# Attention scores kept in an SBUF ring; collected y, centring and skip moved to TensorE and ScalarE in the scan

### Which function is being tuned?

```python
# layer 0, for each image
theta, phi, g = conv1x1(x)                      # 128 x 3136 each
scores = einsum('bdn,bdm->bnm', theta, phi) * DI ** (-0.5)
p = softmax(scores, axis=-1)                    # over m
t = einsum('bdm,bnm->bdn', g, p)
x = batchnorm(conv1x1(t)) + x
# layer 1, for each image and each of 4 branches of 64 channels
xn = layernorm(x)                               # over the 256 channels
u = silu(depthwise_conv3x3(xi @ in_W) + conv_b) # 128 x 3136
for k in range(4):                              # four directions through the image
    delta = softplus(dt_W[k] @ dts + dt_b[k])
    h = h * exp(delta * A[k]) + (delta * u) * B # 16 states for each of 128 channels, step by step
    ys[k] = h . C + Ds[k] * u
y = ys[0] + ys[2] (reversed) + ys[1] + ys[3] (turned back)
out_branch = layernorm(y) @ out_W + skip_scale * xi
# then layernorm over 256 channels and a 256 x 256 projection
```

### What was edited?

In the attention every score tile is made once. ScalarE copies it from PSUM to a ring of 38 tiles in SBUF, VectorE keeps a running maximum, TensorE turns the maxima and spreads them, VectorE subtracts them 29 tiles later in place, ScalarE exponentiates in place one tile after that, TensorE weighs after 32 tiles, and GpSimd adds the denominators. The next image's theta and phi are made while the last tiles drain. All steps of an image are written out in one list. In the scan, the running sum of y is fed to PSUM through an identity matmul and copied out by ScalarE, centring is one matmul with a centring matrix, and the skip is a matmul; ScalarE copies their results. The norm and SiLU multiplications move from GpSimd to VectorE. The convolution of a chunk is split into two groups of three matmuls, and one matmul of the softplus sum (`neg_log`) becomes bfloat16 with three rows.

```diff
-NB = 5
 TWICE = NM * MT - L
+TILES = NC * NM
+MQ = CH // 4
+SUB_LAG, EX_LAG, AV_LAG = 29, 30, 32
+RING = 38
+STEPS = TILES + AV_LAG + 16
...
+            ring = sb("ring", [MT, RING, CH], scope=s)
+            tmax = sb("tmax", [MT, 2, CH], scope=s)
+            mcol = sb("mcol", [MQ, 4], scope=s)
+            acc = sb("acc", [MT, 2, CH], scope=s)
...
+            T = [pp[:, 3 + i, 0:CH] for i in (0, 1)]
+            MB, M0, M1 = (pp[:, i, 0:CH] for i in (5, 6, 7))
...
+            def slot(i):
+                return ring[:, i % RING, :]
+
+            def added(c, m):
+
+                return c * (NM - 1) + max(m, 1) - 1
+
+            def chained(i):
+
+                c, step = divmod(i - (NM - 1 + AV_LAG), NM)
+                return (c, step) if 0 <= c < NC else (None, None)
...
-                def scores_t(b, c, m):
-                    pe.wait_ge(ex, done(NM, b * NC + c, m - NB))
-                    pe.matmul(pp[0:MT, m % NB, 0:CH], ph[:, tile_at(m)], th[:, bass.ds(c * CH, CH)],
-                              start=True, stop=False)
-                    pe.matmul(pp[0:MT, m % NB, 0:CH], ones3[:], nrow[:, bass.ds(c * CH, CH)],
-                              start=False, stop=True).then_inc(st_mm, 1)
...
+                def scores(b, i):
+                    c, m = divmod(i, NM)
+                    pe.wait_ge(cp_s, done(TILES, b, i - 3))
+                    pe.matmul(pp[:, i % 3, 0:CH], ph[:, tile_at(m)], th[:, c * CH:(c + 1) * CH],
+                              start=True, stop=True).then_inc(qk_mm, 1)
...
+                def maxima_spread(b, c):
+                    g = b * NC + c
+                    pe.wait_ge(mc_s, done(1, g))
+                    pe.wait_ge(sub_s, done(TILES, b, c * NM - 1))
+                    for j in range(4):
+                        mm = pe.matmul(pp[:, 5, j * MQ:(j + 1) * MQ], mcol[:, j:j + 1].to_broadcast([MQ, P]),
+                                       ident[0:MQ, 0:MQ], start=True, stop=True)
+                    mm.then_inc(mb_mm, 1)
+
+                def weigh(b, i):
+                    c, m = divmod(i, NM)
+                    pe.wait_ge(ex, done(TILES, b, i))
                     if m == 0:
+                        pe.wait_ge(tr_s, done_two(b * NC + c - 2))
...
+                    pe.matmul(T[c % 2], gT[:, m, :], slot(i), start=(m == 0), stop=(m == NM - 1)).then_inc(av, 1)
...
+                    for i in range(STEPS):
+                        c, m = divmod(i, NM)
+                        if m == 2 and 0 < c <= NC:
+                            maxima_turned(b, c - 1)
+                        if i < TILES:
+                            scores(b, i)
+                        if 0 <= i - AV_LAG < TILES:
+                            weigh(b, i - AV_LAG)
+                        if m == 3 and 0 < c <= NC:
+                            maxima_spread(b, c - 1)
+                        if i == TILES:
+                            pe.wait_ge(a_load, 16 * b + 32)
+                            pe.wait_ge(cp_s, done(TILES, b, TILES - 1))
+                        if 0 <= i - TILES < 2 * NC:
+                            g = (b + 1) * NC + (i - TILES) // 2
+                            (phi if (i - TILES) % 2 else theta)(g, (i - TILES) // 2)
+                        c, step = chained(i)
+                        if c is not None:
+                            chain(b, c, step)
...
+                def keep(b, i):
+                    act.wait_ge(qk_mm, done(TILES, b, i))
+                    if i >= RING:
+                        act.wait_ge(av, done(TILES, b, i - RING))
+                        act.wait_ge(acc_s, done((NM - 1) * NC, b, added(*divmod(i - RING, NM))))
+                    act.copy(slot(i), pp[:, i % 3, 0:CH]).then_inc(cp_s, 1)
+
+                def exponential(b, i):
+                    act.wait_ge(sub_s, done(TILES, b, i))
+                    act.activation(slot(i), slot(i), ACT.Exp, scale=scale).then_inc(ex, 1)
...
+                    for i in range(STEPS):
+                        if 0 <= i - EX_LAG < TILES:
+                            exponential(b, i - EX_LAG)
+                        if i < TILES:
+                            keep(b, i)
+                        if 0 <= i - TILES < 2 * NC and (i - TILES) % 2 == 0:
+                            theta((b + 1) * NC + (i - TILES) // 2, (i - TILES) // 2)
+                        c, step = chained(i)
+                        if c is not None:
+                            chain(b, c, step)
...
+                def add(b, i):
+                    c, m = divmod(i, NM)
+                    pool.wait_ge(ex, done(TILES, b, i))
+                    at, n = own(m), (NM - 1) * NC
+                    if m == 1:
+                        pool.wait_ge(acc_s, done(n, b, added(c, 1) - 1))
+                        pool.wait_ge(den_mm, done_two(b * NC + c - 2))
+                        pool.tensor_tensor(acc[:, c % 2, :], slot(i - 1), slot(i), ALU.add).then_inc(acc_s, 1)
+                    elif m > 1:
+                        pool.wait_ge(acc_s, done(n, b, added(c, m - 1)))
+                        pool.tensor_tensor(acc[at, c % 2, :], acc[at, c % 2, :], ring[at, i % RING, :], ALU.add)\
+                            .then_inc(acc_s, 1)
...
+                def largest(b, i):
+                    c, m = divmod(i, NM)
+                    n = (NM - 1) * NC
+                    if m == 0:
+                        return
+                    dve.wait_ge(cp_s, done(TILES, b, i))
+                    if m == 1:
+                        dve.wait_ge(mt_mm, done_two(b * NC + c - 2))
+                        dve.tensor_tensor(tmax[:, c % 2, :], slot(i - 1), slot(i), ALU.max).then_inc(mx_s, 1)
+                    else:
+                        dve.wait_ge(mx_s, done(n, b, added(c, m - 1)))
+                        dve.tensor_tensor(tmax[:, c % 2, :], tmax[:, c % 2, :], slot(i), ALU.max).then_inc(mx_s, 1)
+
+                def maxima(g):
+                    dve.wait_ge(mt_mm, done_two(g))
+                    dve.wait_ge(mb_mm, done(1, g - 1))
+                    dve.tensor_reduce(mcol[:], pp[0:MQ, 7, :].rearrange("p (j m) -> p j m", j=4), AX, ALU.max)\
+                       .then_inc(mc_s, 1)
+
+                def subtract(b, i):
+                    dve.wait_ge(mb_mm, done(1, b * NC + i // NM))
+                    dve.tensor_tensor(slot(i), slot(i), MB, ALU.subtract).then_inc(sub_s, 1)
...
-                    def maxima(c, odd):
-                        for j, (m0, m1) in enumerate(GROUPS):
-                            dve.wait_ge(s_mm, done(7, b * NC + c, j))
-                            bank = 4 * ((j + odd) % 2)
-                            dve.tensor_reduce(mx[:, bass.ds(c, 1), m0:m1].rearrange("p a n -> p (a n)"),
-                                              pp[0:MT, bank:bank + m1 - m0, 0:CH], AX, ALU.max).then_inc(s_max, 1)
...
+                    for i in range(STEPS):
+                        c, m = divmod(i, NM)
+                        if i < TILES:
+                            largest(b, i)
+                        if m == 2 and 0 < c <= NC:
+                            maxima(b * NC + c - 1)
+                        if 0 <= i - SUB_LAG < TILES:
+                            subtract(b, i - SUB_LAG)
+                        if 0 <= i - TILES < 2 * NC and (i - TILES) % 2:
+                            phi((b + 1) * NC + (i - TILES) // 2, (i - TILES) // 2)
+                        c, step = chained(i)
+                        if c is not None:
+                            chain(b, c, step)
...
+            neg_log = sb("neg_log", [3, P], BF16, scope=s)
+            ones_b = sb("ones_b", [3, CH], BF16, scope=s)
+            centre = sb("centre", [P, P], scope=s)
+            Ds_d = sb("Ds_d", [P, P], scope=s)
+            skip_d = sb("skip_d", [P, DM], scope=s)
...
+            def gathered(T, off):
+
+                q, c = T.q(off), T.chunk(off)
+                p = natural(q, c)
+                if q in (0, 2):
+                    return ya[:, bass.ds(p * CH, CH)], Y
+                return (ya[:].rearrange("p (h w) -> p w h", w=W)[:, bass.ds(p * 8, 8), :],
+                        Y.rearrange("p (w h) -> p w h", h=H))
...
                     pe.wait_ge(p_s, done(PAIRS, T.t(off), 2 * k + 1))
                     if k == 0:
                         pe.wait_ge(yev, done(1, T.t(off - 1)))
+                        passing(pe, "pe")
+                        if T.q(off) == 0:
+                            pe.matmul(Y, Ds_d[:], inputs(T, off), start=True, stop=False)
+                        else:
+                            past, y = gathered(T, off)
+                            pe.matmul(y, ident[:], past, start=True, stop=False)
                     for g in range(NG):
                         mm = pe.matmul(y_ps[g * DG:(g + 1) * DG, 0:CH], sum_n[:],
                                        prod[:, (2 * k + g // 2) % 4, g % 2, :],
-                                       start=(k == 0), stop=(k == NK - 1), tile_position=(0, g * DG))
```

(139 more changed lines are left out.)

322 lines of the change are left out of this document (142 added, 180 removed).

### Where does the old version spend its time?

The page is one execution under the profiler, slowest core; times in us unless marked ns, Lnnn a source line. Parts: engine busy times, 40 slices in busy tenths (PEclk is TensorE's granted clock), DMA queues, the critical chain, the costliest instruction groups (busy, mean ns, idle before and its releaser), DMA issues. The chain is left out here.

```text
span 25660.6 us, 306440 instructions
## 1 busy us (share of the span) xinstructions
PE 21806.5 (85%) x67164; PEld 7633.5 (30%) x67164; DVE 21746.1 (85%) x14552; ACT 15488.8 (60%) x30387; POOL 19837.6 (77%) x10550
## 2 busy tenths in 40 slices
PE   9999999888888888888888888888888888888888
PEld 3444444322222222222222222222222222222223
DVE  4444444599999999999999999999999999999994
ACT  2222222466666666666666666666666666666665
POOL 0000000399999999999999999999999999999995
PEclk9999999988888888888888888888888888888888
DMA  0000000367776776776776776777677777677765
GB/s 23 20 15 15 16 15 16 70 150 150 151 151 150 151 151 149 152 151 150 151 151 149 151 151 150 150 151 151 150 151 151 150 151 151 149 150 151 151 150 136
DMA packets 2037244, 3202.95 MB, mean 125 GB/s; under 512 B 315720, under 2 KB 2026504, under 8 KB 2026640
## 3 DMA queue, kind: packets, MB, share of 16 engines
q1 hardware_dynamic: 2035344, 3182.87, 57.1%
HBM read 1402.39 MB, written 131.24 MB: 60 GB/s over the span
## 5 line engine op out<-in xcount | busy, mean ns | idle before, releaser
L1233 DVE TENSOR_TENSOR_SCAN hb<-ex,hb 128x898 f32<-128x898 f32 x7168 | 14278.4, 2016 | 356.2 <-ACT ex L998 355.8
L1164 POOL TENSOR_TENSOR prod<-hb,wb 128x896 f32<-128x896 f32 x7168 | 13696.8, 1929 | 781.5 <-DVE hb L1233 616.5
L998 ACT ACTIVATE ex<-wb,A 128x448 f32<-128x448 f32 x14340 | 8545.0, 629 | 4099.5 <-DVE hb L1233 4064.0
L1177 POOL TENSOR_TENSOR hb<-wb 128x896 f32<-128x896 f32 x2688 | 5613.5, 2088 | 0.0
L827 PE MATMUL y_ps<-prod,sum_n 128*32 128x448 f32 x28704 | 3792.3, 607 | 1610.8 <-POOL prod L1164 1610.2
L1243 DVE TENSOR_TENSOR hb<-wb,d_ps 128x1792 f32<-128x1792 f32 (+1 forms) x2689 | 4539.1, 1688 | 208.6 <-PE d_ps L818 208.6
L818 PE MATMUL d_ps<-bcs,sel_b 32*128 32x448 f32 x5378 | 3230.2, 685 | 657.9 <-DVE hb L1243 656.2
L564 POOL TENSOR_TENSOR xh<-xc,rs 128x448 f32<-128x448 f32 x112 | 142.6, 1294 | 4664.7 <-ACT rs L516 4664.7
L532 ACT ACTIVATE pex<-pp 128x448 f32<-128x448 f32 x1400 | 760.4, 543 | 3263.1 <-PE pp L401 3222.5
L603 DVE TENSOR_TENSOR acc<-acc,pex 128x448 f32<-128x448 f32 x1344 | 856.0, 637 | 1745.8 <-ACT pex L532 1735.8
L827 PEld LDWEIGHTS y_ps<-prod,sum_n 128*32 128x32 f32 x28704 | 599.8, 112 | 4100.2 <-POOL prod L1164 3221.3
(11 more groups left out here) (163 smaller groups left out, 23337.6 us busy)
## 6 DMA issues: line engine op xcount, KB each, us to landing
wb<-st SPq DMA_DIRECT2D x14368, 112.0 KB, 2.3
wb<-scratch_bc SPq DMA_DIRECT2D x3588, 336.0 KB, 5.7
scratch_bc<-bcs SPq DMA_DIRECT2D x898, 56.0 KB, 6.6
xc_pad<-scratch_xn SPq DMA_DIRECT2D x34, 841.0 KB, 10.1
xc_pad<-scratch_xn SPq DMA_DIRECT2D x34, 840.8 KB, 13.4
xg<-in_x SPq DMA_DIRECT2D x9, 3136.0 KB, 10.2
scratch_xn<-xnp SPq DMA_DIRECT2D x8, 3364.0 KB, 9.6
xs<-scratch_xn SPq DMA_DIRECT2D x231, 116.0 KB, 2.6
```

The costliest lines, as they stand in the source:

```text
L998: ins = act.activation(ex[:, s % 2, 512 * i + 63 * (1 - i):512 * i + 63 * (1 - i) + CH], wb[:, T.par(off), DL + g, :], ACT.Exp, scale=A[:, ...
L1164: pool.tensor_tensor(prod[:, s % 4, :, :], state(k)[:, g:g + 2, :], wb[:, T.par(), CN + k:CN + k + 1, :].to_broadcast([P, 2, CH]), ALU.mult)\
L1177: pool.tensor_tensor(state(k)[:, g:g + 2, :], wb[:, T.par(), DU + g:DU + g + 2, :], wb[:, T.par(), b:b + 1, :].to_broadcast([P, 2, CH]), A ...
L1233: dve.tensor_tensor_scan(o, a, o, 0.0, ALU.mult, ALU.add).then_inc(h_s, 1)
```

### How long did it take before?

| what | value |
|---|---|
| median of 3 runs | 25664.48 us |
| the profiled execution, its time | 25662.41 us |
| its span | 25660.6 us |
| whole span, busy | PE 85%, VectorE (DVE) 85%, ScalarE (ACT) 60%, GpSimd (POOL) 77% |
| attention, about 0 to 4750 us | 8 images |
| scan, about 4870 to 25150 us | 896 turns |
| scan stretch 12000 to 14000 us: centring on DVE (L1272), skip on DVE (L1279), y of the first direction (L1264) | 14.7, 13.7 and 15.8 us in all |
| the same stretch: norm (L1191) and SiLU (L1185) on POOL | 24.9 and 24.3 us in all |
| the same stretch: `neg_log` matmul (L843) on PE | 141.4 us in all |
| one reciprocal in the attention (L578, DVE) | 2.96 us |
| DVE to ACT handoff in the attention (end of L581 at 1205.68, start of L502 at 1205.72) | 0.04 us |
| TensorE weight loads of one run of float32 matmuls in the attention, two a matmul: at 1228 to 1240 us they start 0.37 to 0.38 us apart, at 1220 to 1223 us, after a pause, 0.74 to 0.75 us apart | 0.75 or 1.5 us a matmul |

### What was predicted before the run?

The prediction took a ScalarE-VectorE loop to bound the attention, and VectorE and GpSimd the scan. Savings of 900 and 720 us gave 25664 - 900 - 720 = 24040 us, range 23600 to 24600.

### Faster or slower?

The kernel now needs 2.7% less time.

The changed kernel takes 24973.83 us, median of 4 runs (24968.43 to 24976.97), against 25666.57 us before on the same chip: a ratio of 0.973, 95% interval 0.9713 to 0.9747. That is 693 us saved where about 1620 us were forecast, and outside the range.

A forecast was written before the change was run, and what follows sets the result against it.

The forecast's parts named there:

- two terms of the sum: Whole kernel: savings of 900 us in the attention and 720 us in the scan, taken from 25664 us.
- a loop between two engines: Attention ring: ScalarE and VectorE wait on each other without slack, about 2.3 us a step over 146 steps.
- 336 + 18: Attention, per image: 336 us for 146 steps of the loop, plus 18 us for the chains threaded in.
- 0.64 + 0.62 us on VectorE: Attention loop: VectorE's cost per tile for maximum and subtraction, read from neighbouring operations.
- Values and filling: Attention, start of an image: making the values and filling the ring, 33 us.
- the drain: Attention, end of an image: draining 32 tiles with the next projections, 53 us.
- the last chain: Attention, end of an image: the last chunk's serial chain, 20 us.
- its image of 460 us: Attention: forecast time of one image after the change, saving about 8 x 120 = 960 us, taken as 900.
- The strongest fear: Attention: TensorE's clock falls, matmuls take 1.5 us, an image 650; about 26200 us if y copies hurt; slower 0.04.
- The scan's term: Scan: VectorE and GpSimd bind; a turn falls 0.8 us to 21.8 us, times 896, saving 720 us.
- What the prediction had as room: Scan: ScalarE, busy 1389 of 2000 us, gains 0.9 us and has room; TensorE's added work is paid for.
- the added identity matmul would be paid by the cheaper constant matmul: Scan, TensorE: the cheaper constant matmul pays for the added identity matmul; no separate size given.

### Why was the prediction wrong?

The time fell, as forecast, and a loop between two engines set the attention's pace, as forecast; but two terms of the sum were mis-sized, the first by the larger amount (622 and 292 us). The forecast was 1620 us saved, 900 in the attention and 720 in the scan; 693 us were saved, by the two traces 278 in the attention and 428 in the scan, with 20 lost between the stages.

**The main cause of the measured time in the attention: a closed loop between ScalarE and VectorE, slowed by contention with GpSimd.** TensorE set the pace of the attention before, busy 547 of 580 us, and the change takes about a third of its work away (133 and 61 us of the 547); that leaves room for the time to fall. But the lists make ScalarE copy a score tile, VectorE take its maximum and subtract an older tile, and ScalarE exponentiate the tile before, ahead of the next copy. The prediction saw this loop and gave it 2.3 us a tile. It measured 2.99 us on average over 144 tiles of each image, 431 us where 336 + 18 were forecast. With one step of slack given to the exponential and the weighing, and nothing else changed, the kernel took 23826 us instead of 24974: the loop is the cause.

**The step that failed: "0.64 + 0.62 us on VectorE", the price of the maximum and the subtraction in the loop.** The 0.64 us for the maximum was read from an addition in the old attention, where GpSimd was idle for 97% of the time. The change puts an addition on GpSimd for each tile, and it runs just when the maximum starts. The maximum then took 1.22 us, as two of three maxima did, and 0.62 us when GpSimd was idle. The old trace had this wait too: the few additions that met GpSimd took 0.95 us, but their group's mean was 0.64 us. With the maximum reading one operand from PSUM instead of SBUF, it took 0.62 us throughout, the loop 2.31 us, and the kernel 24502 us: 472 us are this cause, half of the 927 us missed. The loop's estimate of 2.3 us was right for a maximum that does not wait; the duration came from a stage with another neighbour.

**Other terms of an image.** Values and filling took 44 us (33 forecast), the drain 54 (53), the last chain 31 (20). The image before took 597 us, not the 580 us that the prediction took a window of that length to be; from 597 us its image of 460 us would have meant 1096 us saved, not 960, so this slip made its miss smaller by luck. The ring without contention still took 370 us for 144 tiles, not 354. The strongest fear, TensorE at its lower clock through the attention, did not come: the granted clock was 0.90.

**The scan's term: 0.8 us a turn forecast, 0.47 us measured.** VectorE did lose y, centring and skip, but SiLU took 1.63 and the norm 0.97 us on it where 0.62 each was forecast, again with two SBUF operands against a busy GpSimd. That adds 0.34 us a turn to VectorE, as much as the shortfall, but it is not shown to be its cause. With the two operations cut to 8 columns they still took 1.17 and 0.80 us, nearly all of it waiting (0.17 us with GpSimd idle), and the 0.2 us a turn that this did take off VectorE changed the time by 4 us. With the two operations back on GpSimd the kernel took 25081 us: moving them was worth 107 us.

**What the prediction had as room was a limit.** That the added identity matmul would be paid by the cheaper constant matmul failed: TensorE's busy time rose from 18.8 to 19.4 us a turn. The softplus sum of four matmuls took 4.32 us before and 4.24 us after, though one of the four went from 0.89 us an instruction in two instructions to 0.46 us in one. In one such turn TensorE is busy for 2.15 and 2.54 of 4 us ahead of it, and the granted clock while it runs averages 0.58. The other three matmuls ran slower instead: from 0.73, 0.62 and 0.54 us an instruction to 0.92, 0.81 and 0.68. With the constant's matmul back in float32 they took 0.71, 0.61 and 0.54 us and the four together 4.22 us; the kernel took 25065 us, so the cheaper form was worth 91 us. With three idle-time matmuls added a turn, the four took 2.81 us and the kernel 24716 us, 258 us less. So in the first and fourth directions the late delta, by way of ScalarE, bound the turn (22.09 and 22.02 us became 21.30 and 21.58 us). It did in the second too: six of its seven turns fell from 22.35 to 21.60 us, and the seventh rose to 26.64 us, because there the norm waited 6 us for GpSimd; these waits took back 145 us. Only the third, with SiLU on VectorE, stayed (22.34 and 22.39 us). How the scan's shortfall splits between contention and clock stays open: no run kept the two operations on VectorE and took their waiting away.

### What carries over to other kernels?

When no engine is full after a change, look for a loop through the instruction lists: write down, for one step, what each engine does in order and which result of the same step the next one needs; if the circle closes with a distance of one step, its time is the sum of the latencies, and one step of lag can take much of it away (2.99 to 2.03 us a tile here). Take an operation's duration from a stage where the same neighbours run, or from the few cases in the old trace that met them, and for an elementwise VectorE operation beside a busy GpSimd, count its operands in SBUF. Look at an average over directions turn by turn: here six turns gained and one lost as much. A cheaper matmul where TensorE's clock is at its lower level may save little; look at what its neighbours then take.

### What did the runs show of the hardware?

A VectorE maximum of 128x448 with two SBUF operands that started under a GpSimd instruction ended 0.48 us after it, to 0.001 us over 760 cases, whatever was left of it; so did the SiLU multiplications (0.48 us, 224 cases). Cut to 8 columns these ended 0.03 us after it and still took 1.17 us on average. The scans, with two SBUF operands as well, took 2.01 us beside a GpSimd instruction and without one. A multiplication could be passed over: one waited 5.79 us, through three GpSimd instructions that followed without a pause. GpSimd lost too: with SiLU and norm on VectorE its products took 1954 ns on average, with the 8-column forms 1928 ns.

Adding three float32 matmuls to TensorE's pauses in each 22 us turn raised the granted clock of the scan from 0.87 to 0.97 and made the whole kernel 258 us faster.
